# Masked products, two features to a strip: five blocks of pair products in layer 1 where there were eight

## The chip, the cores and the metric

The kernel runs on the 8 cores of one Trainium2 chip. Each core takes 256 of the 2048 samples, in two tiles of 128, and no core waits for another. The time is the device time of the slowest core, in microseconds (us).

## The reference, cut to what matters

For each sample there are 27 vectors of 128 numbers: the dense features and one row out of each of 26 tables. The kernel computes the products of all pairs of these vectors (above the diagonal, 351 of them), and puts them with the dense features through three layers.

```python
combined = jnp.concatenate([dense_features[:, None, :], sparse_features], axis=1)   # (B, 27, 128)
interactions = jnp.einsum('bfd,bgd->bfg', combined, combined)
z = jnp.concatenate([dense_features, interactions[:, _TRIU_I, _TRIU_J]], axis=1)    # 128 + 351
h = jnp.concatenate([z, r_dense_features], axis=1)                                   # 607 columns
h = jnp.maximum(h @ W_top1 + b_top1, 0.0)                                            # 607 x 512
h = jnp.maximum(h @ W_top2 + b_top2, 0.0)                                            # 512 x 256
y = h @ W_top3                                                                       # 256 x 1
```

## The kernel before

**Gathering the features.** 14 tables are gathered row by row on the POOL queue (L338), turned on TensorE (PE) by `turn(k)` (L400; four transposes, two in each tile's last) and copied into `feats` by ScalarE's (ACT's) `turn_move(k)` (L591). The other 12 are read whole and picked with one-hot products (`whole`, `high`, `low`, L366 to L388). The engines' orders are written out by hand at the end of each block; PE's is L502 to L554, ACT's L632 to L686, that of VectorE (DVE) L762 to L807.

**Pieces.** Whole tables and weights come through a ring of six stage buffers on the SP queue (`load_piece`, L290). A value is split in a high and a low part, so that two or three fp32r products give the precision of fp32: ACT rounds the piece (`piece_high`, L565), DVE subtracts (`piece_low`, L709). The weights of layer 1 are four pieces of two blocks (1024 columns), numbers NO to NO+3, the dense ones first; W2 is a fifth.

**The products.** For tile t, `gram_quarter(t, 0..3)` (L416) computes a 26 x 26 matrix per sample, four samples at a time in four strips of 32 rows. Each quarter is moved from PSUM to `products_sb` by `gram_move(n)`: even quarters by ACT (L607), odd ones by DVE (L728).

**The sort.** `sort_pairs(t)` (L429, L432) brings the samples to the columns again: for each output strip j and each strip s of samples it takes the products of the features j, j+4, ... with one matmul against an identity. The result is seven blocks of 32 samples per strip: strip j of block c holds the 26 products of feature 4c+j+1, of which the weights use those below the diagonal. As the 26th feature ends in the middle of a block, strips 2 and 3 have a second, 32 column matmul (L432). A matmul on fp32 data is two records in the trace.

**Layer 1.** `split_pairs(t)` rounds the seven blocks out of PSUM to `z_high` (ACT L615 and DVE L737, half of the samples each), then DVE makes `z_low` (L745, L746). `layer1(t)` (L464) then adds up 23 products of 128 x 128 by 128 x 512: 3 for the dense block, which need no sort, then 14 with `z_high`, then 6 with `z_low`. In tile 0 they are issued in parts, with the last two transposes of tile 1 between them, and after them come the products of tile 1:

```python
layer1(0, PAIRS_HIGH)
layer1(0, 4)
turn(6)
layer1(0, 8)
turn(7)
layer1(0)
gram_quarter(1, 0)
```

`gram_quarter(1, 0)` waits for the move of `turn(7)`. Tile 1's dense products run ahead of `sort_pairs(1)`, and `layer2_low(0)` between its sort and the rest of `layer1(1)`.

Of the kernel before, what the change touches and what calls it, by code (L numbers as in the profile page):

```python
# [28 lines left out]
F32 = mybir.dt.float32  # L29
F32R = mybir.dt.float32r  # L30
I32 = mybir.dt.int32
# [29 lines left out]
def build_tower(nc, dense, ids, onehot_ids, tables, w1, w2, b2, w3, y_out):  # L61
# [29 lines left out]
    FULL = PC - 1  # L91
    KC = PC + 1
    assert SLOTS - 1 - QUAD * FULL == QUAD // 2
# [12 lines left out]
    BY_ACT = QUARTERS // 2  # L106
    GROUP_SLOTS = [len(range(j, NG, QUAD)) for j in range(QUAD)]
    LAST_ROW = STRIP * (QUAD - 1) + NG

# [3 lines left out]
    with ExitStack() as ctx:  # L113
# [34 lines left out]
        products_sb = sb("products_sb", [P, RUNS, NG])  # L148
# [9 lines left out]
        ident = sb("ident", [P, P])  # L158
# [29 lines left out]
        cleared = sem("cleared")  # L188
# [13 lines left out]
        gram_out_act = sem("gram_out_act")  # L202
        gram_out_dve = sem("gram_out_dve")
# [3 lines left out]
        z_last_ready = sem("z_last_ready")  # L207
# [19 lines left out]
        W1_CHUNKS = [KC - 2] + list(range(0, KC - 2, 2))  # L227
        for c in W1_CHUNKS:
            pieces.append((w1[c:c + 2].rearrange("c p n -> p c n"), w1_high[:, c:c + 2, :], w1_low[:, c:c + 2, :]))
        DENSE_PIECE = NO  # L230
        W2_PIECE = len(pieces)
# [5 lines left out]
        def landed(n):  # L237

            return 32 if n < NO else 16
# [5 lines left out]
        def w1_parts_made(c):  # L245

            return parts_made(NO + W1_CHUNKS.index(c - c % 2))

        def staged(n):
            p, a, b = pieces[n][0].shape  # L250
            return stage[0:p, n % STAGES, 0:a * b].rearrange("p (a b) -> p a b", b=b)
# [5 lines left out]
        def quarter_products(quarter):  # L257

            src = gram[:, quarter, 0:QUARTER_RUNS * NG].rearrange("p (i g) -> p i g", g=NG)
            return products_sb[:, quarter * QUARTER_RUNS:(quarter + 1) * QUARTER_RUNS, :], src  # L260
# [14 lines left out]
        def sorted_pairs(rows, strips, chunks):  # L275

            return gram[rows, strips, chunks.start * RUNS:chunks.stop * RUNS].rearrange("p s (c i) -> p s c i", i=RUNS)

        def z_part(z, rows, t, strips, chunks):

            return z[rows, chunks, t * P:(t + 1) * P].rearrange("p c (s i) -> p s c i", s=QUAD)[:, strips]
# [4 lines left out]
        def _(sp):  # L286
# [3 lines left out]
            def load_piece(n):  # L290
# [20 lines left out]
            for n in range(NO, len(pieces)):  # L311
                load_piece(n)
                if n == DENSE_PIECE:
                    sp.dma_start(second[:, :], w1[KC]).then_inc(second_in, 16)
# [7 lines left out]
        def _(pool):  # L322

            for k, count in enumerate(ROW_COUNTS):
                pool.iota(minus_first_i[:, k:k + 1], pattern=[[0, 1]], base=0,
                          channel_multiplier=-count).then_inc(numbers_made, 1)
            pool.memset(ident[:, :], 0.0).then_inc(ident_zero, 1)
            pool.wait_ge(ident_zero, 1)
            pool.affine_select(out=ident[:, :], in_=ident[:, :], compare_op=ALU.not_equal, fill=1.0,
                               base=0, pattern=[[-1, P]], channel_multiplier=1).then_inc(ident_ready, 1)  # L330
# [13 lines left out]
        def _(pe):  # L344
# [91 lines left out]
            products = [(z_high, w1_high, PC), (z_high, w1_low, PC), (z_low, w1_high, PC)]  # L436
# [9 lines left out]
            def layer1(t, count=len(products)):  # L446
# [3 lines left out]
                for k in range(first, layer1_made[t]):  # L450
# [4 lines left out]
                    if t == 0 and PAIRS_HIGH <= k < PAIRS_LAST and c % 2 == 0 and w is w1_high:  # L455
# [4 lines left out]
                    if k == PAIRS_LAST:  # L460
                        pe.wait_ge(z_last_ready, 2 * (t + 1))
# [95 lines left out]
        def _(act):  # L557
# [36 lines left out]
            def dense_parts():  # L594
# [4 lines left out]
                act.copy(z_high[:, PC, :], dense_t[:, :]).then_inc(dense_high_ready, 1)  # L599

            def gram_move(n):
                act.wait_ge(gram_ready, n + 1)
                t, quarter = divmod(n, QUARTERS)
                if t > 0:
                    act.wait_ge(sorted_ready, t)
                to, src = quarter_products(quarter)
                act.copy(to, src).then_inc(gram_out_act, 1)  # L607

            def split_pairs(t):

                act.wait_ge(sorted_ready, t + 1)
                if t == 0:
                    act.wait_ge(cleared, 3)
                rows, strips, chunks = slice(0, LAST_ROW), slice(0, QUAD // 2), slice(0, PC)
# [249 lines left out]
```

## Time and profile before

| | us |
|---|---|
| median of 3 runs | 96.21 (96.19 to 97.87) |
| the profiled execution: device time | 95.64 |
| its span (slowest core, core 3) | 93.8 |
| spans of the eight cores | 86.7 to 93.8 |
| PE busy, of the span | 72.8 (78%) |
| DVE / ACT / POOL busy | 47.4 / 37.9 / 31.7 |
| DMA: 11.56 MB, mean | 123 GB/s |

PE is busy for most of the span; the rows below say which of its stretches follow each other without a wait, and what it waits for in the others. Matmuls overlap, so a mean duration of one is longer than the distance between two.

### The profile page before, as it was taken

What the parts mean: (1) busy time and instruction counts of PE and PEld (TensorE: products, weight loads), DVE (VectorE), ACT (ScalarE), POOL (GpSimd) and SP (SyncE); (2) the same over time, 40 slices, a digit from 0 to 9 for tenths busy, and PEclk for the clock granted to TensorE, in tenths of its full rate; (3) what the DMA queues carried; (4) which work ended last, traced back from release to release, by engine and by line L of the source; (5) the groups of instructions that cost most, each with busy time, mean ns of one, the idle gap of its engine ahead of it and who ended that gap; (6) DMA issues with size and microseconds to landing.
All of it is one profiled execution on the core that took longest, in us unless ns stands there. A gap on an engine that the chain in (4) does not pass through costs nothing.

```text
span 93.8 us, 2203 instructions; the slowest of 8 cores (86.7 to 93.8 us)
## 1 busy us (share of the span) xinstructions
PE 72.8 (78%) x931; PEld 59.9 (64%) x931; DVE 47.4 (50%) x115; ACT 37.9 (40%) x69; POOL 31.7 (34%) x36
## 2 busy tenths in 40 slices
PE   0068989653999999879995949339999939999881
PEld 0057859523787988679884938227787738578570
DVE  1879908974051992076397590663940221082040
ACT  6050639004931736320958485904642610020511
POOL 3777887881586008710777400000000000000000
PEclk9999999995559999999999999975579999999999
DMA  0799999999995799799836850000000000000000
GB/s 8 87 253 236 209 223 217 226 225 229 243 267 147 178 230 230 169 230 375 241 58 203 220 183 11 0 0 7 0 0 0 7 0 7 7 0 0 0 0 0
DMA packets 5011, 11.56 MB, mean 123 GB/s; under 512 B 1119, under 2 KB 1902, under 8 KB 5002
## 3 DMA queue, kind: packets, MB, share of 16 engines
q1 hardware_dynamic: 4106, 9.59, 40.5%
q0 software_dynamic: 896, 1.84, 9.4%
q8 instruction: 7, 0.11, 0.5%
q14 instruction: 2, 0.02, 0.1%
HBM read 11.42 MB, written 0.00 MB: 122 GB/s over the span
## 4 chain that ended last, share of the span: by engine, by line
PE 66%; issue 13%; DMA 8%; DVE 4%; ACT 4%; SPq 3%; DVEq 0%
PE acc L366 16%; PE acc L464 13%; PE acc L379 9%; PE acc L388 8%; DMA stage<-tbl 8%; PE turned L400 4%; PE gram L416 4%; PE gram L429 4%; DVE w_low L709 3%; PE acc L492 2%; PE gram L353 1%; SPq L298 1%; ACT w_high L565 1%; ACT table_high L565 1%; PE turned L475 1%
## 5 line engine op out<-in xcount | busy, mean ns | idle before, releaser
L338 POOL DMA_INDIRECT rows<-tbl,idx x28 | 30.9, 1102 | 20.2 <-PE turned L400 12.8
L366 PE MATMUL acc<-onehot_whole,stage 125*128 125x256 f32 x72 | 20.5, 450 | 0.7 <-DMA stage<-tbl 0.7
L366 PEld LDWEIGHTS acc<-onehot_whole,stage 125*128 125x128 f32 x72 | 16.3, 232 | 4.6 <-DMA stage<-tbl 1.0
L709 DVE TENSOR_TENSOR table_low<-stage,table_high 125x1024 fp32r<-125x1024 f32 x8 | 9.7, 1217 | 10.1 <-issue 8.3
L700 DVE TENSOR_SCALAR onehot<-onehot_row 128x512 fp32r<-128x512 f32 x32 | 11.3, 423 | 2.5 <-ACT onehot_row L576 2.5
L565 ACT CAST table_high<-stage 125x1024 fp32r<-125x1024 f32 x8 | 8.4, 1052 | 10.1 <-issue 7.2
L591 ACT COPY feats<-turned 128x512 f32<-128x512 f32 (+1 forms) x8 | 8.1, 1006 | 9.5 <-PE turned L400 8.4
L379 PE MATMUL acc<-onehot,table_high 125*128 125x256 f32 x64 | 9.5, 294 | 2.7 <-issue 2.2
L585 ACT COPY feats<-acc 128x128 f32<-128x128 f32 (+1 forms) x16 | 7.1, 553 | 9.1 <-issue 3.5
L700 DVE TENSOR_SCALAR onehot_whole<-onehot_row 128x256 f32<-128x256 f32 x36 | 8.0, 294 | 5.4 <-PE acc L366 2.5
L379 PEld LDWEIGHTS acc<-onehot,table_high 125*128 125x128 f32 x64 | 8.1, 190 | 3.6 <-issue 2.6
L388 PE MATMUL acc<-onehot,table_low 125*128 125x256 f32 x64 | 8.6, 284 | 0.9 <-issue 0.9
L388 PEld LDWEIGHTS acc<-onehot,table_low 125*128 125x128 f32 x64 | 8.0, 192 | 1.1 <-issue 1.1
L416 PE MATMUL gram<-feats 128*26 128x26 f32 x512 | 5.5, 192 | 4.1 <-issue 4.1
L709 DVE TENSOR_TENSOR w_low<-stage,w_high 128x1024 fp32r<-128x1024 f32 x5 | 6.0, 1222 | 4.4 <-ACT w_high L565 4.3
L416 PEld LDWEIGHTS gram<-feats 128*26 128x26 f32 x512 | 4.9, 103 | 5.2 <-issue 5.2
L400 PE MATMUL turned<-ident,rows 128*128 128x128 f32 x28 | 5.7, 308 | 2.6 <-issue 2.6
L464 PE MATMUL acc<-w_high,z_high 128*128 128x512 f32 x16 | 7.6, 476 | 0.1
L353 PE MATMUL gram<-onehot_id,pick 12*128 12x256 f32 x12 | 3.4, 388 | 5.0 <-ACT onehot_id L636 5.0
L464 PE MATMUL acc<-w_low,z_high 128*128 128x512 f32 x16 | 7.0, 437 | 0.0
L353 PEld LDWEIGHTS gram<-onehot_id,pick 12*128 12x128 f32 x12 | 2.3, 250 | 5.9 <-issue 5.8
L565 ACT CAST w_high<-stage 128x1024 fp32r<-128x1024 f32 x5 | 5.2, 1060 | 1.7 <-issue 1.7
(62 smaller groups left out, 70.4 us busy)
## 6 DMA issues: line engine op xcount, KB each, us to landing
stage<-tbl SPq DMA_DIRECT2D x10, 480.0 KB
stage<-w SPq DMA_DIRECT2D x5, 512.0 KB, 5.8
stage<-tbl SPq DMA_DIRECT2D x2, 600.0 KB
rows<-tbl,idx POOLq DMA_INDIRECT x28, 5.6
h<-w SPq DMA_DIRECT2D x1, 256.0 KB, 4.5
stage<-tbl SPq DMA_DIRECT2D x10, 20.0 KB
dense_t<-dense SPq DMA_DIRECT2D x1, 128.0 KB
w_all<-w SPq DMA_DIRECT2D x1, 128.0 KB
```

The source lines that it names most:

```text
L338: pool.indirect_dma_start(out=rows[:, x, :], out_offset=None, in_=tables[f], in_offset=bass.IndirectOffsetOnAxis(ap=idx[:, t, f:f + 1], ax ...
L366: last = pe.matmul(acc[:, g % 2, 0:S], lhsT=staged(n)[:, c, :], rhs=onehot_whole[0:RP, c, :], start=(c == 0), stop=(c == RC_OF[n] - 1))
L379: pe.matmul(acc[:, g % 2, j * S:(j + 1) * S], lhsT=pieces[n][1][:, c, :], rhs=onehot[0:RP, SPLIT.index(g) % ONEHOT_RING, j, c, :], start=( ...
L388: last = pe.matmul(acc[:, g % 2, j * S:(j + 1) * S], lhsT=pieces[n][2][:, c, :], rhs=onehot[0:RP, SPLIT.index(g) % ONEHOT_RING, j, c, :], ...
L400: last = pe.transpose(turned[:, k % 2, j * P:(j + 1) * P], rows[:, x, :], ident[:, :])
L416: last = pe.matmul(gram[STRIP * s:STRIP * s + NG, quarter, i * NG:(i + 1) * NG], lhsT=sample[:, 0:NG], rhs=sample[:, 1:SLOTS], start=True, ...
L464: done = pe.matmul(layer1_out[t], lhsT=z[:, c, t * P:(t + 1) * P], rhs=w[:, c, :], start=(k == 0), stop=(k == len(products) - 1))
L565: act.copy(pieces[n][1], staged(n)).then_inc(piece_high_ready, 1)
L585: act.copy(slot_columns(t, 1 + NX + n, k), src[:, :, t, :, :]).then_inc(onehot_out, 1)
L591: act.copy(slot_columns(t, 1 + q * QUAD, n), turned[:, k % 2, 0:n * P].rearrange("p (x s i) -> p x s i", x=n, s=QUAD)).then_inc(turned_out, 1)
L700: last = dve.tensor_scalar(to, onehot_row[:, g % ONEHOT_RING, 0:k, :], float(c), None, ALU.is_equal)
L709: dve.tensor_sub(low, staged(n), high).then_inc(piece_ready, 1)
```

## The change

- DVE multiplies each quarter of the products by a mask when it moves it (`gram_move`, now all four quarters and none on ACT), so that products above the diagonal become zero. The mask, and two further columns of `products_sb` (zeros and the row of the bias), are made at the start of the kernel by two more POOL iotas and seven small DVE instructions; three DVE memsets of spare rows go.
- Rows that the mask frees take the products of another feature: `sort_pairs` adds the features 9 to 12 at rows 16 and up of block 0, and the features 1 to 8 at rows 24 and up of blocks 1 and 2. Each pair of strips has three matmuls of 128, 32 and 64 columns that add up in PSUM; shifting is done by taking another window of a wider identity.
- Layer 1 has four blocks of pairs and one of dense features: 3 + 8 + 4 = 15 products per tile. `split_pairs` handles 4 blocks of 128 rows in place of 7.
- The weights of layer 1 are three pieces (blocks 3 and dense; 1 and 2; 0). The host still lays them out as before, so each strip is fetched from the blocks it needs: 3, 8 and 8 DMAs in place of one each for four pieces.
- The hand-written order is else as it was; `layer1(0, 4)` and `layer1(0, 8)` now hold all the 12 pair products of tile 0, and the last `layer1(0)` is empty.

```diff
-    FULL = PC - 1
-    KC = PC + 1
+    ZC = 4
+    KC = ZC + 1
+    FIRST_G, LAST_G = 1 + 3 * QUAD, SLOTS - 1
...
+        W1_PIECES = [slice(3, 5), slice(1, 3), slice(0, 1)]
...
+        def w1_loads(n):
+            to = staged(n)
+            if n == DENSE_PIECE:
+                flat = w1.rearrange("c p n -> (c p) n")
+                return [(to[0:P - STRIP, 0, :], w1[PC - 1, 0:P - STRIP]),
+                        (to[P - STRIP:P, 0, :], flat[P - STRIP + 1:P + 1]),
+                        (to[:, 1, :], w1[PC])]
+            big, small, rows = (slice(4, 6), slice(0, 2), 24) if n == DENSE_PIECE + 1 else (slice(3, 4), slice(2, 3), 16)
+            loads = []
+            for j in range(QUAD):
+                for chunks, first, count in ((big, 0, rows), (small, rows, STRIP - rows)):
+                    loads.append((to[STRIP * j + first:STRIP * j + first + count],
+                                  w1[chunks, STRIP * j:STRIP * j + count].rearrange("c f n -> f c n")))
+            return loads
...
+                elif n < W2_PIECE:
+                    for to, source in w1_loads(n):
+                        sp.dma_start(to, source).then_inc(piece_in[n], 16)
...
             def sort_pairs(t):
-                pe.wait_ge(gram_out_act, BY_ACT * (t + 1))
-                pe.wait_ge(gram_out_dve, BY_ACT * (t + 1))
+                pe.wait_ge(gram_out, QUARTERS * (t + 1))
+                def pick_rows(s, down):
+                    return wide_ident[STRIP * s:STRIP * s + NG, STRIP * (s + 1) - down:STRIP * (s + 2) - down]
                 for j in range(QUAD):
                     for s in range(QUAD):
                         src = products_sb[STRIP * s:STRIP * s + NG, :, :].rearrange("p i g -> p g i")
-                        pick_rows = ident[STRIP * s:STRIP * s + NG, STRIP * s:STRIP * (s + 1)]
                         to = gram[STRIP * j:STRIP * (j + 1), s, :]
-                        last = pe.matmul(to[:, 0:GROUP_SLOTS[j] * RUNS], lhsT=pick_rows, rhs=src[:, j:NG:QUAD, :],
-                                         start=True, stop=True)
-                        if GROUP_SLOTS[j] == FULL:
-                            last = pe.matmul(to[:, FULL * RUNS:PC * RUNS], lhsT=pick_rows,
-                                             rhs=src[:, QUAD * FULL + j - QUAD // 2, :], start=True, stop=True)
+                        pe.matmul(to[:, 0:4 * RUNS], lhsT=pick_rows(s, 0), rhs=src[:, FIRST_G - 1 + j::QUAD, :],
+                                  start=True, stop=False)
+                        pe.matmul(to[:, 0:RUNS], lhsT=pick_rows(s, 16), rhs=src[:, 2 * QUAD + j, :],
+                                  start=False, stop=False)
+                        last = pe.matmul(to[:, RUNS:3 * RUNS], lhsT=pick_rows(s, 24), rhs=src[:, j:2 * QUAD:QUAD, :],
+                                         start=False, stop=True)
                 last.then_inc(sorted_ready, 1)
...
-            products += [(z_high, w, c) for c in range(FULL) for w in (w1_high, w1_low)]
-            PAIRS_LAST = len(products)
-            products += [(z_high, w1_high, FULL), (z_high, w1_low, FULL)]
+            products += [(z_high, w, c) for c in (3, 1, 2, 0) for w in (w1_high, w1_low)]
             PAIRS_LOW = len(products)
-            products += [(z_low, w1_high, c) for c in range(FULL)]
+            products += [(z_low, w1_high, c) for c in (3, 1, 2, 0)]
...
             piece_high(NO + 2)
-            gram_move(0)
-            piece_high(NO + 3)
-            gram_move(2)
             split_pairs(0)
             turn_move(5)
-            piece_high(NO + 4)
+            piece_high(W2_PIECE)
...
-                dve.tensor_copy(to, src).then_inc(gram_out_dve, 1)
+                mask = below[:, :].unsqueeze(1).to_broadcast([P, QUARTER_RUNS, NG])
+                dve.tensor_mul(to[0:LAST_ROW], src[0:LAST_ROW], mask[0:LAST_ROW]).then_inc(gram_out, 1)
...
             piece_low(NO + 2)
-            gram_move(1)
-            piece_low(NO + 3)
-            gram_move(3)
+            dve.wait_ge(mask_made, 3)
+            for quarter in range(QUARTERS):
+                gram_move(quarter)
             split_pairs(0)
...
-            gram_move(5)
+            gram_move(QUARTERS)
+            gram_move(QUARTERS + 1)
             split_h1(0)
-            gram_move(7)
+            gram_move(QUARTERS + 2)
+            gram_move(QUARTERS + 3)
             split_pairs(1)
```

## Rows read from the trace of the kernel before

**Rows 1.** View of the cores: span and mean granted TensorE clock.

```profile
core 3: 93.8 us, clock 0.927
...
core 7: 86.7 us, clock 0.961
```

**Rows 2.** Chain that ended last, core 3: start, us, what.

```profile
57.47 0.70 ACT feats L591
...
58.39 1.07 ACT w_high L565
...
59.48 1.21 DVE w_low L709
...
60.91 1.22 DVE w_low L709
...
62.55 1.02 PE gram L429 x10
...
64.70 3.28 PE acc L464 x7
...
71.03 1.84 PE acc L464 x8
```

**Rows 3.** Groups by line and shape: xcount, busy us, mean ns of one.

```profile
L716 DVE TENSOR_TENSOR stage<-stage,h 128x512 f32<-128x512 f32 x1 | 0.7, 682 | 0.0
L746 DVE TENSOR_TENSOR z_low<-gram,z_high 122x384 fp32r<-122x384 f32 x4 | 2.2, 558 | 0.1
L745 DVE TENSOR_TENSOR z_high<-gram,z_high 58x64 fp32r<-58x64 f32 x4 | 0.9, 228 | 0.1
L737 DVE CAST z_high<-gram 122x448 fp32r<-122x448 f32 x2 | 1.2, 624 | 6.5 <-PE gram L432 6.5
```

**Rows 4.** The sort's matmuls, same view.

```profile
L429 PE MATMUL gram<-products_sb,ident 26*32 26x192 f32 x32 | 3.8, 527 | 0.0
L429 PE MATMUL gram<-products_sb,ident 26*32 26x224 f32 x32 | 2.4, 591 | 1.9 <-DVE products_sb L728 1.9
L432 PE MATMUL gram<-products_sb,ident 26*32 26x32 f32 x32 | 2.2, 240 | 0.0
```

**Rows 5.** Timeline of core 3, the move of the last transposes.

```profile
71.06 0.64 ACT L591 COPY feats<-turned 128x256 f32<-128x256 f32 x1 [1.07 <-PE turned L400]
...
72.80 1.29 PE L416 MATMUL gram<-feats 128*26 128x26 f32 x128
```

**Rows 6.** Timeline of PE on core 3: two waits inside the products.

```profile
59.73 0.34 PE L416 MATMUL gram<-feats 128*26 128x26 f32 x18 [1.23 <-issue]
...
60.00 0.66 PE L400 MATMUL turned<-ident,rows 128*128 128x128 f32 x4
...
76.58 1.11 PE L416 MATMUL gram<-feats 128*26 128x26 f32 x107 [1.63 <-issue]
```

**Rows 7.** Core 3 by windows: us, busy (xcount) of PE, PEld, DVE, ACT, POOL, PE clock.

```profile
64.60:68.90 4.30, 4.30 (x17) 3.49 (x13) 3.88 (x9) 2.44 (x4) 0.00 (x0) 0.50 0.00 0
59.72:74.96 15.24, 13.33 (x252) 10.41 (x252) 7.28 (x15) 6.76 (x12) 0.00 (x0) 0.78 0.01 2
```

**Rows 8.** Core 7 by windows, around its first products of layer 1.

```profile
58.00:60.00 2.00, 2.00 (x7) 1.61 (x6) 1.78 (x5) 1.91 (x3) 0.00 (x0) 0.50 0.00 0
60.00:62.00 2.00, 2.00 (x12) 1.69 (x11) 1.89 (x4) 1.18 (x2) 0.00 (x0) 0.97 0.00 0
```

**Rows 9.** Core 5 by windows, the first products of tile 1's layer 1.

```profile
74.00:76.00 2.00, 2.00 (x8) 1.40 (x6) 0.00 (x0) 0.00 (x0) 0.00 (x0) 0.50 0.00 0
```

**Rows 10.** Timeline of the SP queue on core 3: issues of weight pieces.

```profile
39.94 10.63 SPq L301 DMA_DIRECT2D stage<-w  x4
```

**Rows 11.** DMA issues: count, KB each, median us from issue to landing.

```profile
stage<-w SPq DMA_DIRECT2D x5, 512.0 KB, 5.8
```

**Rows 12.** Timeline of DVE on core 3, the start.

```profile
4.21 1.34 DVE L767 MEMSET z_low<- 32x1536 f32 x1 [0.27 <-issue]
6.17 1.10 DVE L700 TENSOR_SCALAR onehot_whole<-onehot_row 128x256 f32<-128x256 f32 x5 [0.61 <-ACT onehot_row L576]
```

More of the change, by code:

```diff
@@ L90, in build_tower @@
     PC = pair_chunks(SLOTS)
[L91 to L93 removed]
+    ZC = 4
+    KC = ZC + 1
+    FIRST_G, LAST_G = 1 + 3 * QUAD, SLOTS - 1
+    assert PC == 7 and LAST_G == FIRST_G + 3 * QUAD + 1
     H1, H2 = w1.shape[2], w2.shape[1]
@@ L105, in build_tower @@
     QUARTER_RUNS = RUNS // QUARTERS
-    BY_ACT = QUARTERS // 2
-    GROUP_SLOTS = [len(range(j, NG, QUAD)) for j in range(QUAD)]
     LAST_ROW = STRIP * (QUAD - 1) + NG
+    BIAS_ROW = NG - 1
     STAGES, TABLE_RING, ONEHOT_RING = 6, 3, 2
@@ L147, in build_tower @@
         w3_all = sb("w3_all", [P, H2])
-        products_sb = sb("products_sb", [P, RUNS, NG])
+        products_sb = sb("products_sb", [P, RUNS, NG + 2])
+        strip_row_i = sb("strip_row_i", [P, 1], I32)
+        strip_row = sb("strip_row", [P, 1])
+        column_i = sb("column_i", [P, NG], I32)
+        column = sb("column", [P, NG])
+        below = sb("below", [P, NG])
+        is_bias = sb("is_bias", [P, 1])
         z_high = sb("z_high", [P, KC, S], F32R)
@@ L226, in build_tower @@
                            table_high[0:RP, slot, :, :], table_low[0:RP, slot, :, :]))
-        W1_CHUNKS = [KC - 2] + list(range(0, KC - 2, 2))
-        for c in W1_CHUNKS:
-            pieces.append((w1[c:c + 2].rearrange("c p n -> p c n"), w1_high[:, c:c + 2, :], w1_low[:, c:c + 2, :]))
+        W1_PIECES = [slice(3, 5), slice(1, 3), slice(0, 1)]
         DENSE_PIECE = NO
+        for chunks in W1_PIECES:
+            pieces.append((None, w1_high[:, chunks, :], w1_low[:, chunks, :]))
         W2_PIECE = len(pieces)
@@ L245, in w1_parts_made @@
         def w1_parts_made(c):
-            return parts_made(NO + W1_CHUNKS.index(c - c % 2))
+            return parts_made(NO + [n for n, chunks in enumerate(W1_PIECES) if chunks.start <= c < chunks.stop][0])
         def staged(n):
-            p, a, b = pieces[n][0].shape
+            p, a, b = (pieces[n][1] if pieces[n][0] is None else pieces[n][0]).shape
             return stage[0:p, n % STAGES, 0:a * b].rearrange("p (a b) -> p a b", b=b)
@@ L259, in quarter_products @@
             src = gram[:, quarter, 0:QUARTER_RUNS * NG].rearrange("p (i g) -> p i g", g=NG)
-            return products_sb[:, quarter * QUARTER_RUNS:(quarter + 1) * QUARTER_RUNS, :], src
+            return products_sb[:, quarter * QUARTER_RUNS:(quarter + 1) * QUARTER_RUNS, 0:NG], src
         def h1_blocks(t, step):
@@ L273, in turned_step, with sorted_pairs, z_part @@
             return layer1_turned[t][step][:, 0:width * P].rearrange("p (m b) -> p m b", b=P)
[L275 to L281, printed above, removed]
+        def sorted_pairs(strips):
+            return gram[:, strips, 0:ZC * RUNS].rearrange("p s (c i) -> p s c i", i=RUNS)
+        def z_part(z, t, strips):
+            return z[:, 0:ZC, t * P:(t + 1) * P].rearrange("p c (s i) -> p s c i", s=QUAD)[:, strips]
         block = ctx.enter_context(nc.Block())
@@ L313, in _ @@
                 if n == DENSE_PIECE:
-                    sp.dma_start(second[:, :], w1[KC]).then_inc(second_in, 16)
+                    sp.dma_start(second[:, :], w1[PC + 1]).then_inc(second_in, 16)
             sp.dma_start(b2_row[:, :], b2).then_inc(small_in, 16)
@@ L598, in dense_parts @@
                          dense_t[:, :].rearrange("p (t s i) -> p t s i", t=TILES, s=QUAD)).then_inc(dense_in_feats, 1)
[L599 to L607, printed above, removed]
+                act.copy(z_high[:, ZC, :], dense_t[:, :]).then_inc(dense_high_ready, 1)
             def split_pairs(t):
                 act.wait_ge(sorted_ready, t + 1)
-                if t == 0:
-                    act.wait_ge(cleared, 3)
-                rows, strips, chunks = slice(0, LAST_ROW), slice(0, QUAD // 2), slice(0, PC)
-                act.copy(z_part(z_high, rows, t, strips, chunks), sorted_pairs(rows, strips, chunks)).then_inc(z_high_act, 1)
+                strips = slice(0, QUAD // 2)
+                act.copy(z_part(z_high, t, strips), sorted_pairs(strips)).then_inc(z_high_act, 1)
             def relu1(t):
@@ L711, in add_second @@
             def add_second():
-                dve.wait_ge(piece_in[DENSE_PIECE], 16)
+                dve.wait_ge(piece_in[DENSE_PIECE], landed(DENSE_PIECE))
                 dve.wait_ge(second_in, 16)
@@ L764, in _ @@
             dve.memset(ones_f[:, :], 1.0).then_inc(ones_made, 1)
-            dve.memset(z_high[P - STRIP:P, 1:PC, :].bitcast(F32), 0.0).then_inc(cleared, 1)
-            dve.memset(z_high[P - STRIP:P, 0, :].bitcast(F32), 1.0).then_inc(cleared, 1)
-            dve.memset(z_low[P - STRIP:P, 0:FULL, :].bitcast(F32), 0.0).then_inc(cleared, 1)
+            dve.memset(products_sb[:, :, NG:NG + 1], 0.0).then_inc(mask_made, 1)
+            dve.wait_ge(rows_numbered, 2)
+            dve.tensor_scalar(strip_row_i[:, :], strip_row_i[:, :], STRIP - 1, None, ALU.bitwise_and).then_inc(rows_made, 1)
+            dve.tensor_copy(column[:, :], column_i[:, :]).then_inc(rows_made, 1)
+            dve.wait_ge(rows_made, 2)
+            dve.tensor_copy(strip_row[:, :], strip_row_i[:, :]).then_inc(rows_made, 1)
+            dve.wait_ge(rows_made, 3)
+            dve.tensor_scalar(below[:, :], column[:, :], strip_row[:, 0:1], None, ALU.is_ge).then_inc(mask_made, 1)
+            dve.tensor_scalar(is_bias[:, :], strip_row[:, :], float(BIAS_ROW), None, ALU.is_equal).then_inc(rows_made, 1)
+            dve.wait_ge(rows_made, 4)
+            dve.tensor_copy(products_sb[:, :, NG + 1:NG + 2], is_bias[:, :].unsqueeze(1).to_broadcast([P, RUNS, 1])).then_inc(mask_made, 1)
             ones(0)
```

55 lines of the change are left out of this document (24 added, 31 removed).

## The prediction

> **What bounds the kernel now.** I read the cores first: core 3 ends last, 7 us after core 7 [rows 1], so what counts is core 3's own order of work. Then its chain of waits from the end of the gathering. It runs ACT's move of a transpose, ACT's rounding of the third weight piece, DVE's subtraction of that piece, DVE's subtraction of the fourth, and only then the sort at 62.55 [rows 2]. The products had ended at 60.07 (their last 18 records ran 0.34 us from 59.73 on) and PE's transposes behind them at 60.66 [rows 6], so here PE waits for the weights' preparation on ACT and DVE. From 62.55 on PE itself is the chain: the sort, layer 1 from 64.70, tile 1's products from 72.80 [rows 5], its sort and its layer 1. Next, by windows, the clock that PE was granted: 0.50 (1.2 GHz) for the first 4.3 us of layer 1 on core 3 [rows 7], about half as long on core 7 [rows 8]. On core 3 the first seven products, at 0.50, take 3.28 us, 0.47 each; the last eight, at full clock (2.4 GHz), 1.84, 0.23 each [rows 2].
>
> **Layer 1, tile 0.** 23 products become 15. In time, what goes is the last part, eight products at full clock: -1.84 us [rows 2]. But they were also the cover of `turn(7)`. ACT moves its transposes from 71.06 to 71.70, and tile 1's products, which wait for that move, begin at 72.80 behind the eight products [rows 5]. Without them PE is free at 71.03 and can go on at 71.70 plus a signal of some 0.1 (an estimate; on the chain ACT's rounding ends at 59.46 and DVE starts at 59.48, and PE loads weights first): a new wait of 0.8 us. Nothing stands between, so it is lower only if the move is faster.
>
> **Start of the sort, tile 0.** The fourth piece goes, and the third is one block of 512 columns. ACT still starts it at 58.39, behind the move of `turn(4)`. Its 1.07 us for 1024 columns become some 0.56, half and a little more. DVE's 1.21 become 0.68, the time of L716 on 512 columns [rows 2, 3]. Then come four masked moves. Two DVE instructions that subtract out of PSUM, 64 columns in 228 ns and 384 in 558, give 1.03 ns per column, so 0.38 us for 208 columns. Before, the sort began 0.42 after the last subtraction's end at 62.13, for one move and the signal. So now 58.39 + 0.56 + 0.03 + 0.68 + 3 x 0.38 + 0.42 = 61.2, against 62.55: -1.3 us. The bounds: -1.75, where PE itself is the limit (its transposes end at 60.66 [rows 6]), and 0, if the weights come late. On that, SP: the last four weight pieces are issued from 39.94 to 50.57, nearly all of it waiting for buffers, and a piece lands 5.8 us after its issue [rows 10, 11]. 3 + 8 + 8 DMAs are 15 more than before, at some 0.4 us each 6 us of issuing, but they begin at 39 and end near 47.3; landed by 53, they are there when ACT comes to the third piece at 58.39. W2 is queued behind them and has to wait for its buffer until about then anyway.
>
> **The two sorts.** 24 matmuls per tile become 48, with the same 3,584 columns. The trace of before shows no chain of three on one strip, so I bound it. The sort now lasts 2.15 us, from 62.55 to layer 1 at 64.70 [rows 2]. Floor: columns alone count, +0. Ceiling: records alone count, its 48 become 96, +2.15. Between: from 32 to 192 columns a record grows from 240 to 527 ns [rows 4], 1.8 ns per column, so one of 128 takes 0.41 and one of 64 takes 0.30. I add up the records of one strip of samples over the four output strips. Before: 4 x 0.591 + 4 x 0.527 + 4 x 0.240 = 5.4 us, of which 2.15 were seen, a share of 0.40, since output strips run beside each other. After: 8 x 0.41 + 8 x 0.24 + 8 x 0.30 = 7.6 us; times 0.40 is 3.0, +0.9 per tile. I take that value, as it is by the rows of these very instructions, and nothing for the slightly longer stride of `products_sb`.
> The Trainium skill has a rule that speaks against this part (TensorEngine Tiling (Array Packing), Instruction Overhead): a matmul carries some 60 cycles of overhead, so that one of a single column lasts as long as one of 60. By that page, as an estimate, 48 more records a tile at 25 ns (60 cycles at 2.4 GHz) would be +1.2 us where I have +0.9, and the whole sum -2.0; no row here isolates that overhead.
>
> **Layer 1, tile 1.** Again eight products fewer, at full clock: -1.84. Ahead of them `split_pairs` rounds 256 columns in place of 448; L737 takes 624 ns for 448 [rows 3], and with 1.03 ns per column 0.43 for 256: -0.2, as it stands on the path between the sort and these products. The low parts are two subtractions of 256 columns, 0.43 each; they are done some 1.3 us after the sort, and the products that need them come behind eight others (1.84 us) that start about 0.5 after it: covered.
>
> **What I cost at nothing.** The mask: DVE's memsets end at 5.55 and its next work waits for ACT until 6.17 [rows 12]; seven small instructions take less than the three memsets did, and POOL's iotas lie ahead of its wait for the indices. ACT's four moves fewer are off the path. Tile 1's moves, now all on DVE: the last follows its quarter by 0.4 us, while PE has layer 2's high products and three dense ones, some 2 us, before the second sort; without that cover it would cost 0.4. PE's waits inside the products, 1.23 and 1.63 us [rows 6], end at no semaphore. Between them lie 252 matmul and 252 load records [rows 7], which with a few waits make 512 instructions. So they look like the supply of instructions. The change adds 80 records per tile, which in tile 1 moves the wait from the third quarter to the end of the fourth; I leave its length as it is.
>
> **Sum** on core 3: -1.3 + 0.9 - 1.84 + 0.8 + 0.9 - 0.2 - 1.84 = -2.6 us. The profiled execution took 95.64 (a span of 93.8 and 1.8 around it), so it would take 93.0. The median of the runs is 0.6 higher; from it, 93.6, 2.7% less. What a measurement of this kernel can tell from no change is about 2%, a time of 94.3.
>
> **Rivals.**
> (a) The sort is bound by its columns: +0 in place of +0.9 per tile, 91.8. For it: the columns are the same. Against: six records in a row on one strip must follow each other, where there were two or four.
> (b) The clock comes back sooner. If core 3's slow stretch in layer 1 is like core 7's [rows 7, 8], some 2.2 us shorter, five products cost 0.23 in place of 0.47: -1.2, 92.4. For it: PE's idle time ahead of the sort shrinks from 1.9 to 0.6 us. Against: core 3 held 0.50 through 4.3 us of unbroken work, so what comes before need not set it.
> (c) The clock falls in tile 1. On core 5 the stretch of the dense products there ran at 0.50 [rows 9]. With eight products fewer and 0.8 us more idle time ahead this is likelier; if it reaches the twelve products that are left, they cost 0.24 more each: +2.9, 96.5.
> (d) The sort starts no earlier (the strips of weights land late, or DVE's four moves in a row are slower than reckoned): +1.3, 94.9.
> (e) Slower than before: records on one strip overlap neither each other nor those of other output strips. The 7.6 us worked out above then stand in full in each sort, +4.6 over my value, and the time is 93.6 + 2 x 4.6 = 102.8. It turns the sign from +2.2 per tile on, and passes 2% at +3.2. Against: in the sort of before the same sum was 2.5 times what was seen.
> That the products aren't removed is no rival: their list is plain in the code.
>
> **How the numbers follow.** The forecast, 93.6, with 92.6 to 94.7 for the uncertainty of the sort alone: 0.47. (a) 0.14, (b) 0.10, (c) 0.13, (d) 0.08, (e) 0.08. The range takes in (a), most of (c) and, from 93.6, the sort's ceiling (+1.25 per tile): 91.7 to 96.1. Faster by over 2%: three quarters of the forecast, (a) and (b), 0.59. Within 2%: the rest of it, (c) and (d), 0.33. Slower: (e), 0.08.
>
> **What would show it.** 15 products of layer 1 per tile, of 0.23 or 0.47 us each. A wait of PE of about 0.8 us for ACT's last move, ahead of tile 1's products. A sort in tile 0 that begins 1.2 us after the products' end, not 2.5. Some 3.0 us from its first record to layer 1, not 2.15. The 1.6 us wait late in tile 1's fourth quarter. I am wrong if the sort falls outside 2.15 to 4.3 us, if ACT waits for the weights' DMAs at the third piece, or if the granted clock over layer 1 of the slowest core differs from before.

## The result and the profile after

The changed kernel takes 104.87 us (median of 10 runs, 103.01 to 107.78) against 96.2 (10 runs, 94.61 to 97.87): 1.087 times the time before, with a 95% interval of 1.074 to 1.100. The ratio compares only executions in the faster of two states that the chip shows (the medians stand at 1.090), while the ratios of the experiments below are of all runs and would read, by the faster state alone (one or two such runs of before), e1 0.946, e2 1.122, e3 0.936, e4 1.177, e5 0.984, e6 0.959, e7 0.971 and e8 1.019. The prediction, 93.6 us (91.7 to 96.1), was wrong in sign and size; the nearest of its rivals is (e), put at 102.8 with a chance of 0.08. The profiled execution took 103.65 us.

The cores of the kernel after. All are later than before, and core 3 again ends last; it answers to [rows 1]:

```profile
core 3: 101.9 us, clock 0.881
core 4: 97.8 us, clock 0.895
```

The chain that ended last, core 3 of the kernel after (start, us, what), which answers to [rows 2]:

```profile
59.26 0.34 PE gram L446 x18
59.60 0.59 PE turned L430 x4
...
68.32 3.28 PE acc L494 x7
71.60 0.85 PE turned L430 x4
72.45 2.68 PE acc L494 x8
75.14 0.23 PE turned L430 x2
75.39 0.63 ACT feats L621
76.07 1.29 PE gram L446 x84
...
79.00 1.24 issue
...
90.70 1.15 PE acc L528 x4
91.85 4.11 PE acc L494 x12
```

Layer 1 has its 15 products, and the eight that went are gone; but from the transposes' end (60.19) to the first product (68.3) there are 8 us, and again 8 us before 90.70. That is the sort. Its groups by line and shape, for both tiles together (xcount, busy us, mean ns of one), to be read beside [rows 4]:

```profile
L461 PE MATMUL gram<-products_sb,wide_ident 26*32 26x128 f32 x64 | 15.3, 407 | 0.0
L465 PE MATMUL gram<-products_sb,wide_ident 26*32 26x64 f32 x64 | 13.2, 293 | 0.0
L463 PE MATMUL gram<-products_sb,wide_ident 26*32 26x32 f32 x64 | 9.5, 237 | 0.0
```

One record is as long as was estimated from [rows 4] (0.41, 0.30, 0.24 us). What is new is the first number behind the bar: 64 records of 128 columns keep PE busy for 15.3 us, 0.24 each. As each is 0.407 us long, only 1.7 of them are under way at a time (64 x 0.407 / 15.3); before, 32 records of 527 ns took 3.8 us, 0.12 each, 4.4 at a time.

The timeline of the kernel after on core 3 (start, us, engine, line) shows how they are strung, and the move of the weights ahead of them:

```profile
57.64 0.64 ACT L595 CAST w_high<-stage 128x512 fp32r<-128x512 f32 x1
58.31 0.69 DVE L724 TENSOR_TENSOR w_low<-stage,w_high 128x512 fp32r<-128x512 f32 x1 [2.67 <-ACT w_high L595]
58.92 1.21 DVE L744 TENSOR_TENSOR products_sb<-gram,below 122x208 f32<-122x208 f32 x4
...
60.19 0.62 PE L461 MATMUL gram<-products_sb,wide_ident 26*32 26x128 f32 x2
60.63 0.24 PE L463 MATMUL gram<-products_sb,wide_ident 26*32 26x32 f32 x1
60.64 0.42 PE L461 MATMUL gram<-products_sb,wide_ident 26*32 26x128 f32 x1
...
60.88 0.41 PE L461 MATMUL gram<-products_sb,wide_ident 26*32 26x128 f32 x1
...
61.12 0.42 PE L461 MATMUL gram<-products_sb,wide_ident 26*32 26x128 f32 x1
...
61.59 0.41 PE L461 MATMUL gram<-products_sb,wide_ident 26*32 26x128 f32 x1
...
68.25 0.80 PE L494 MATMUL acc<-w_high,z_high 128*128 128x512 f32 x1
```

A new pair of strips (a block of 32 rows by 32 columns of the array) comes on at 60.64, 61.12, 61.59, each time as the third record of the one before starts (the first of its 32 column records, 60.63): one each 0.477 us, which is the distance its own two records of 128 columns take (0.24 each). 16 blocks by 0.477 are 7.6 us, and the last block's remaining records make it 8.06.

Stages of core 3, worked out from the starts of the first and last instruction of each in the two timelines, and in that of the first experiment (e1, below), in us:

| stage | before | after | forecast for the difference | measured | e1 |
|---|---|---|---|---|---|
| start of tile 0's products, from the span's start | 55.56 | 54.82 | 0 | -0.74 | 55.56 |
| those products, first to last | 4.32 | 4.59 | 0 | +0.27 | 4.49 |
| last product to the sort | 2.67 | 0.78 | -1.3 | -1.89 | 0.90 |
| sort, tile 0 | 2.07 | 8.06 | +0.9 | +5.99 | 1.53 |
| layer 1 to tile 1's products | 8.17 | 7.82 | -1.84 + 0.8 | -0.35 | 5.14 |
| tile 1's products to its sort | 7.10 | 6.71 | 0 | -0.39 | 6.94 |
| sort, tile 1 | 2.32 | 7.85 | +0.9 | +5.53 | 1.52 |
| from there to the end | 11.56 | 11.17 | -1.84 - 0.2 | -0.39 | 9.56 |

The differences add up to +8.0, which is what the span grew by. The sorts alone are +11.5; the two shares of layer 1, which should have given back 3.1, gave 0.7. The granted clock says why. Windows of core 3 after: us, then busy time of PE, PEld, DVE, ACT, POOL, then PE's clock and the DMA's share and GB/s; the two sorts and the two shares of layer 1 behind them:

```profile
60.20:68.20 8.00, 8.00 (x96) 6.41 (x96) 0.00 (x0) 0.00 (x0) 0.00 (x0) 0.52 0.01 2
68.20:74.20 6.00, 6.00 (x17) 4.79 (x17) 3.15 (x7) 3.35 (x4) 0.00 (x0) 0.51 0.01 3
82.80:90.60 7.80, 7.80 (x97) 5.92 (x96) 0.00 (x0) 0.00 (x0) 0.00 (x0) 0.82 0.01 2
90.60:95.60 5.00, 5.00 (x17) 4.08 (x16) 1.55 (x5) 0.37 (x1) 0.00 (x0) 0.60 0.00 0
```

PE was granted 0.50 (1.2 GHz) soon after the sort began and kept it through most of layer 1. The first seven products take 3.28 us, just as in [rows 2], but the eight behind the transposes still take 2.68 where eight at full clock took 1.84. The sort hardly depends on this clock: 8.06 us at a mean of 0.52, 7.85 at 0.82.

### The profile page after: what moved, and what is told of

It reads as the page before. It is cut to its first block, busy times and chain, and to the rows that moved or that the text cites. A ratio compares the mean times of both kernels' runs of the same rounds, so it can differ in the third digit from the quotient of the medians.

```text
span 101.9 us, 2375 instructions; the slowest of 8 cores (97.8 to 101.9 us)
## 1 busy us (share of the span) xinstructions
PE 82.6 (81%) x1011; PEld 68.2 (67%) x1011; DVE 43.3 (42%) x118; ACT 34.8 (34%) x64; POOL 31.9 (31%) x38
## 3 DMA queue, kind: packets, MB, share of 16 engines
q0 software_dynamic: 896, 1.84, 8.4%
## 4 chain that ended last, share of the span: by engine, by line
PE 75%; issue 12%; DMA 6%; ACT 4%; SPq 1%; DVE 0%; DVEq 0%
PE acc L396 16%; PE acc L494 11%; PE acc L409 8%; PE acc L418 8%; PE gram L461 6%; PE gram L465 6%; DMA stage<-tbl 6%; PE gram L446 5%; PE turned L430 4%; PE gram L463 4%; PE acc L522 2%; ACT feats L621 2%; PE acc L528 2%; PE gram L383 1%; PE turned L505 1%
## 5 line engine op out<-in xcount | busy, mean ns | idle before, releaser
L461 PE MATMUL gram<-products_sb,wide_ident 26*32 26x128 f32 x64 | 15.3, 407 | 0.0
L465 PE MATMUL gram<-products_sb,wide_ident 26*32 26x64 f32 x64 | 13.2, 293 | 0.0
L715 DVE TENSOR_SCALAR onehot<-onehot_row 128x512 fp32r<-128x512 f32 x32 | 11.5, 427 | 2.5 <-ACT onehot_row L606 2.5
L463 PEld LDWEIGHTS gram<-products_sb,wide_ident 26*32 26x32 f32 x64 | 8.9, 140 | 3.2
L463 PE MATMUL gram<-products_sb,wide_ident 26*32 26x32 f32 x64 | 9.5, 237 | 0.0
L750 DVE CAST z_high<-gram 128x256 fp32r<-128x256 f32 x2 | 0.8, 425 | 17.9 <-PE gram L465 17.9
L635 ACT CAST z_high<-gram 128x256 fp32r<-128x256 f32 x2 | 0.7, 373 | 22.4 <-PE gram L465 22.4
```

The lines of the kernel that those rows point to most:

```text
L461: pe.matmul(to[:, 0:4 * RUNS], lhsT=pick_rows(s, 0), rhs=src[:, FIRST_G - 1 + j::QUAD, :], start=True, stop=False)
L463: pe.matmul(to[:, 0:RUNS], lhsT=pick_rows(s, 16), rhs=src[:, 2 * QUAD + j, :], start=False, stop=False)
L465: last = pe.matmul(to[:, RUNS:3 * RUNS], lhsT=pick_rows(s, 24), rhs=src[:, j:2 * QUAD:QUAD, :], start=False, stop=True)
L715: last = dve.tensor_scalar(to, onehot_row[:, g % ONEHOT_RING, 0:k, :], float(c), None, ALU.is_equal)
```

## The experiments

Three theories of why the sort is slow were set against each other. N: each record has a cost of its own, so that twice as many cost more. A: adding into the same columns of PSUM makes a record wait for the one before. Q: records enter PE in the order of the program, a block can only take so many ahead, and one that can take no more holds everything queued behind it, also what is meant for idle blocks. Times of kernels with a ratio are the quotient of medians, each with the kernel before run on the same chip (95.69 us, 92.48 to 96.16, for e1 to e4; 94.53, 92.19 to 96.18, for e5 to e8; 95.4, one run, for e10 and e11).

**e1, the three parts outside.** The same 48 matmuls in another order: all first parts, then all second, then all third. `pick` issues one of the three matmuls just as the change has it.

```diff
-                for j in range(QUAD):
-                    for s in range(QUAD):
...
+                for part, j, s in [(part, j, s) for part in range(3) for j in range(QUAD) for s in range(QUAD)]:
+                    src = products_sb[STRIP * s:STRIP * s + NG, :, :].rearrange("p i g -> p g i")
+                    last = pick(part, j, s, src, gram[STRIP * j:STRIP * (j + 1), s, :])
```

> The changed kernel with one edit: the sort's three kinds of matmul become the outer loop (all 16 of 128 columns, then all 16 of 32, then all 16 of 64), so that the matmuls that follow each other lie on different strips. Same 48 matmuls, same columns, same additions. Theory A (adding): a matmul that adds to columns waits until the one before has written them; between two of one strip there are now 15 others, so by A too it falls to about 3. Theory N (number): each of 96 records costs 83 ns wherever it stands; by N the sort stays at 8 us and the kernel at 104 to 105.

Measured: 89.68 us (87.5 to 90.31, 5 runs), 0.937 of before, and every run below every run of before. The sort lasts 1.53 and 1.52 us. Its groups in e1 have the same records, and a tenth to a seventh of the busy time:

```profile
L461 PE MATMUL gram<-products_sb,wide_ident 26*32 26x128 f32 x64 | 1.5, 401 | 0.1
L461 PE MATMUL gram<-products_sb,wide_ident 26*32 26x32 f32 x64 | 1.4, 224 | 0.0
L461 PE MATMUL gram<-products_sb,wide_ident 26*32 26x64 f32 x64 | 1.4, 284 | 0.0
```

Windows of e1's core 3, PE alone in the first line: us, PE busy (xcount), clock, and the DMA's two numbers. Then all engines over the sort, and over layer 1:

```profile
60.94:61.08 0.14, 0.12 (x16) 1.00 0.40 117
...
60.95:62.48 1.53, 1.52 (x96) 1.14 (x96) 0.00 (x0) 0.00 (x0) 0.00 (x0) 1.00 0.04 11
62.48:67.62 5.14, 4.43 (x26) 3.38 (x21) 3.14 (x7) 4.10 (x6) 0.00 (x0) 1.00 0.01 3
```

All 16 blocks have their first record under way within 0.14 us. Neither the number of records nor their length can be what costs 8 us: N is out. And with the short sort the clock stays at 1.00 on this core in this execution (87.5 us, the fastest of the five), so that layer 1 gets down to 5.14 us.

**e2, no adding.** The order of the changed kernel; every part overwrites its columns, so that the sums of the features are left out.

```diff
-                                  start=True, stop=False)
+                                  start=True, stop=True)
...
-                                  start=False, stop=False)
+                                  start=True, stop=True)
...
-                                         start=False, stop=True)
+                                         start=True, stop=True)
```

> The changed kernel, its order of matmuls untouched, but each of the sort's matmuls overwrites its columns where two of three added to them (the sums of two features are left out, so layer 1 gets other numbers). By A (a matmul that adds waits for the write of the one before) the sort falls to about 3 us. By Q (third load on one strip holds the queue) and by N (cost per record) it stays at 8.0.

Measured: 103.78 us, 1.085 of before; the sorts take 8.01 and 7.89. A is out.

**e3, the first part only.** The second and third parts are left out, and with them the features 1 to 12 of layer 1.

```diff
-                        pe.matmul(to[:, 0:RUNS], lhsT=pick_rows(s, 16), rhs=src[:, 2 * QUAD + j, :],
-                                  start=False, stop=False)
-                        last = pe.matmul(to[:, RUNS:3 * RUNS], lhsT=pick_rows(s, 24), rhs=src[:, j:2 * QUAD:QUAD, :],
-                                         start=False, stop=True)
```

> The changed kernel with the sort's matmuls of 32 and of 64 columns left out (the features 1 to 12 are left out of layer 1). Each strip then has two records in a row, as most strips had before the change. By Q, no load waits for a place, and the 16 matmuls run side by side: sort 1.0 to 1.5 us. By N, 32 records at 83 ns: 2.7 us. By A (the second record of an fp32 matmul adds to the first in every kernel) about 1.5. The rest of the change stands bare here: both sorts about 6.7 us shorter than in the changed kernel, 90 to 92 us in all.

Measured: 86.58 us, 0.905 of before, and less than the 90 to 92 expected; the sorts take 0.65 and 0.66, and core 3's mean clock is 0.980 where the change has 0.881. The records of 128 columns, 15.3 us busy in the change, are 1.5 us busy here: they run beside each other, as in e1, when a block has no others in a row behind them. So the other 64 records cost 0.9 us in e1's order and 7.3 in that of the change.

**e4, the kernel before, split.** Nothing of the change; each pair of strips has three matmuls in a row in place of one or two, with the same columns.

```diff
-                        last = pe.matmul(to[:, 0:GROUP_SLOTS[j] * RUNS], lhsT=pick_rows, rhs=src[:, j:NG:QUAD, :],
-                                         start=True, stop=True)
+                        groups = src[:, j:NG:QUAD, :]
+                        cuts = [0, 4, 5, 7] if GROUP_SLOTS[j] == PC else [0, 4, 6]
+                        for first, end in zip(cuts, cuts[1:]):
+                            last = pe.matmul(to[:, first * RUNS:end * RUNS], lhsT=pick_rows, rhs=groups[:, first:end, :],
+                                             start=True, stop=True)
```

> The kernel before with one edit: each of the sort's matmuls of 224 or 192 columns is cut, at the same place in the order, into pieces of 128, 32 and 64 (or 128 and 64) columns, so that each strip has three matmuls in a row as after the change; nothing is added up, no mask, layer 1 has its 23 products. By Q both sorts grow from 2.1 us to about 8, and the kernel from 96 to 107 or 108 us, more if PE's clock falls with it. By A (nothing is added up) the sorts stay at 2 to 3 us, 96 to 98. By N (96 records) 8 us too.

Measured: 110.31 us (108.33 to 111.4, 4 runs), 1.153 of before. Its groups of 128 columns, and the windows of its first sort and the layer 1 behind it, on core 1:

```profile
L432 PE MATMUL gram<-products_sb,ident 26*32 26x128 f32 x64 | 15.8, 414 | 1.3 <-DVE products_sb L731 1.3
```

```profile
62.55:70.80 8.25, 8.25 (x97) 6.63 (x97) 0.00 (x0) 0.00 (x0) 0.00 (x0) 0.50 0.01 2
70.80:78.90 8.10, 8.10 (x31) 6.37 (x29) 4.16 (x9) 4.17 (x5) 0.00 (x0) 0.73 0.01 2
```

The kernel before, with no mask, no shifted identity and no new weights, has the same slow sort as soon as six records follow each other on a block. The loss is in the order of the sort and in nothing else of the change.

**e5, e10 and e11: how many blocks take turns.** The edit is the one of e1 with another list: in e5 the parts lie between the output strips and the strips of samples, so four blocks with four row strips take turns; in e10 four blocks of one row strip; in e11 two.

```diff
-                for part, j, s in [(part, j, s) for part in range(3) for j in range(QUAD) for s in range(QUAD)]:
+                for part, j, s in [(part, j, s) for j in range(QUAD) for part in range(3) for s in range(QUAD)]:
...
+                for part, j, s in [(part, j, s) for s in range(QUAD) for part in range(3) for j in range(QUAD)]:
...
+                for part, j, s in [(part, j, s) for j in range(QUAD) for half in range(2) for part in range(3) for s in (2 * half, 2 * half + 1)]:
```

> The changed kernel; the sort's loops are output strip, part, strip of samples, so that matmuls on one strip stand four apart instead of one after the other or sixteen apart. Theory Q (a strip that cannot take the next load holds the loads of all that stand behind) expects four strips at work at once instead of one: per output strip two records of 128 columns one after the other, 0.24 us each, and two of 32, so 0.5 to 0.65 us, and a sort of 2.1 to 2.9 us, kernel 91 to 93. If instead the order only matters by how often PE changes its row strip, this order changes it as often as the parts outermost do, and the sort takes 1.5 us.

> The changed kernel; the sort's loops are strip of samples (32 rows of the array), part, output strip (32 columns): the twelve matmuls on one strip of rows stand together, and those on one 32 x 32 block stand four apart, as in the order output strip, part, strip of samples, whose sort took 2.45 us. If the place that waits is that of a 32 x 32 block, the sort takes about 2.5 us again. If it is that of a strip of rows, all the four blocks of it wait for each other, and the sort is near 8 us.

> The changed kernel; the sort's matmuls are issued for two strips of samples in turn (128 and 128 columns, 32 and 32, 64 and 64), so that two blocks of the array alternate. If a block with six records ahead of it holds everything behind and only those blocks work whose turn it is, two work at a time, and the sort takes half of 8.0 us, 4.0; one at a time gave 8.0, four 2.45. If two in turn are enough to keep the queue moving, 2.5 or less. If the order only counts by what stands directly behind, also 2.5.

Measured: e5 90.96 us (one run; 0.962 of before), e10 91.14 (one; 0.955), e11 96.33 (95.86 and 96.79; 1.010). PE's timeline on core 3 has each first sort in one line, its 96 records in a row; first e5, then e10, then e11:

```profile
60.72 2.56 PE L461 MATMUL gram<-products_sb,wide_ident 26*32 26x128 f32 x96
```

```profile
60.76 2.52 PE L461 MATMUL gram<-products_sb,wide_ident 26*32 26x128 f32 x96
```

```profile
57.96 4.35 PE L461 MATMUL gram<-products_sb,wide_ident 26*32 26x128 f32 x96
```

To the first product of layer 1 these are 2.49, 2.45 and 4.28 us. One block at a time gives 8.06, two about half of it, four less than a third, sixteen 1.53. That e5 and e10 are equal says that what is held is the single block: whether the four share their rows or their columns of the array makes no difference.

**e7, two in a row, then one.** As e1, but the parts of 128 and 64 columns stand together: four records in a row on a block, and the 32 columns after all of them.

```diff
+                for part, j, s in [(part, j, s) for parts in ((0, 2), (1,)) for j in range(QUAD) for s in range(QUAD) for part in parts]:
```

> The changed kernel; the sort first issues for each strip the matmuls of 128 and of 64 columns one after the other, then in a second round those of 32. Each strip has four records in a row, as two output strips had in the kernel before, never six. Strict Q (a third load in a row on one strip holds the queue, as it waits for the first matmul) expects about 16 x 0.48 us for the first round, a sort near 8 us. Q with room for some waiting instructions per strip (before, four records in a row ran beside other strips) expects 1.5 to 2.2 us. Theory N (cost per record) was already out at 1.5 us for the same 96 records.

Measured: 89.4 us (89.05 and 89.74), 0.946 of before. PE's timeline on core 3:

```profile
60.89 2.27 PE L461 MATMUL gram<-products_sb,wide_ident 26*32 26x128 f32 x96
```

Four records in a row don't stop the others as six do: the sort lasts 2.20 us, 0.7 longer than e1's, not 6.5. So Q in its strict form, where a third load in a row already holds the queue (near 8 us), is out: a block has room for some records beyond the one that runs. No run varied that room by itself, but the starts fit two limits. In the change the next block comes on when four of the six records are left, one running and three waiting. In e7, with four on each block, eight blocks start at once, 32 records, and the ninth only 0.42 us after the first. The windows of the sort's PE records on core 3 show no new one in the second 0.1 us (us, PE busy (xcount), clock, the DMA's two numbers):

```profile
60.89:61.00 0.11, 0.11 (x8) 1.00 0.00 0
61.00:61.10 0.10, 0.10 (x8) 1.00 0.00 0
```

Before, twelve blocks start at once, eight with two records and four with four, 32 again; in e1 and e8, with two on each, all sixteen do. That a queue holds the records is read from these orders and starts; the queue itself is in no trace.

**e8, the kernel before with its 32 column matmuls last.** If four in a row cost a little, before has some of that too: its strips 2 and 3 have four.

```diff
-                        if GROUP_SLOTS[j] == FULL:
...
+                for rest in (False, True):
...
+                            elif GROUP_SLOTS[j] == FULL:
```

> The kernel before with only the sort's order changed: the 32 column matmuls of output strips 2 and 3 come after all others instead of each behind its own. If the sort of before was itself held by strips with four records in a row (its last output strip began 1 us late), it falls from 2.1 us to 1.1 to 1.4 and the kernel to 94 to 95 (twice 0.7 to 1.0 us; PE is on the chain at both sorts). If not, the sort stays at 2.1.

Measured: 94.1 us (93.44 to 94.43, 4 runs), 0.995 of before, no difference that can be told. The sort itself, PE's timeline on core 3:

```profile
63.63 1.09 PE L431 MATMUL gram<-products_sb,ident 26*32 26x224 f32 x32 [0.79 <-DVE products_sb L730]
64.42 0.68 PE L434 MATMUL gram<-products_sb,ident 26*32 26x32 f32 x16
```

From 63.63 to the first product it lasts 1.41 us, where before had 2.07 on the same core: the two records more in a row cost about the 0.7 that e7 showed.

**e6, the last transposes earlier.** e1, and one step in the order of PE: the four products with the low parts move behind `turn(7)`, to cover the wait for its move.

```diff
             turn(6)
-            layer1(0, 8)
+            layer1(0, 4)
             turn(7)
             layer1(0)
             gram_quarter(1, 0)
```

> The first experiment's kernel (parts of the sort outermost) with one more edit: the transposes of turn(7) stand four products before the end of tile 0's layer 1 instead of behind it. If the new wait of 1.1 us between those transposes and tile 1's products is the wait for ACT's move that the prediction priced at 0.8, four products of 0.23 cover 0.9 of it: 0.8 to 0.9 us less than the first experiment, 88.8. If tile 1's products are held by something else that ends then (instructions, layer 1's last result), the time stays at 89.7.

Measured: 88.39 us (87.88 to 89.09, 5 runs), 0.935 of before, every run below every run of before. PE's timeline on core 0, which held full clock here in both kernels, first e1:

```profile
63.08 0.38 PE L430 MATMUL turned<-wide_ident,rows 128*128 128x128 f32 x2
64.17 1.29 PE L446 MATMUL gram<-feats 128*26 128x26 f32 x128 [0.71 <-ACT feats L620]
```

and e6:

```profile
61.42 0.38 PE L430 MATMUL turned<-wide_ident,rows 128*128 128x128 f32 x2
61.55 1.16 PE L493 MATMUL acc<-w_high,z_low 128*128 128x512 f32 x4
62.65 1.29 PE L446 MATMUL gram<-feats 128*26 128x26 f32 x128
```

The wait of 0.71 is gone, and the stretch from layer 1's first product to tile 1's falls from 5.15 to 4.34 us. In the time of the slowest core it can't be told from e1 (0.935 and 0.937, on two chips). Of the kernels that leave nothing out, it has the lowest median; it beats both kernels.

## Why the prediction was wrong, point by point

**The sorts: the step that failed.** "+0.9 per tile" measured +6.0 and +5.5. What failed is the factor of 0.40. It was read off a kernel whose blocks have two or four records in a row, and taken over to one with six. What a block lets pass beside it is no constant share: with four in a row the sort takes 2.20 us (e7), with six 8.06 in the change and 8.24 in e4. That the 7.6 us of summed records come within 0.5 us of this is luck: they are the 24 records of one strip of samples, each at its full length, with the four strips of samples beside each other. The trace has all 16 blocks one after the other, and the records of one block closer than their length (0.24 us apart where they last 0.41). In [rows 4] nothing warns of this. But the start of that sort does show how the 0.40 came about, windows of PE on core 3 before:

```profile
62.54:62.66 0.12, 0.11 (x12) 0.12 (x22) 0.50 0.00 0
```

12 matmul records and 22 loads were under way in the first 0.12 us, on twelve blocks. The question to ask was what lets the later ones pass the first, and whether six in a row on one block would still let them. Rival (a) named the six in a row as a point against it and the forecast then gave them a share of 0.40 all the same.

**Rival (e)** had the size, by the same lucky 7.6 us per sort, but only half the mechanism. It let the four strips of samples run beside each other, and here they wait too; and the waiting belongs to this order, not to the records: in e1 the same 96 overlap to 1.53 us. Its argument against, that the same sum had been 2.5 times what was seen, was the weak one, as it too was a reading of the short rows.
The Trainium skill (TensorEngine Tiling (Array Packing), Key Properties) has the tiles of the array load and multiply independently of each other; the trace of e1 agrees (16 blocks under way within 0.14 us), while in the order of the change the blocks come on one each 0.477 us. The section Instruction Overhead of the same page of the Trainium skill, some 60 cycles per matmul, taken in the prediction as a price per record, would be 96 x 25 ns = 2.4 us for a sort's records one behind the other, an estimate; e1 measures 1.53, 16 ns each, and the change 83 ns each (8.0 / 96), so as a price per record the measurements decide against it here. The Trainium skill gives it there as the latency of one matmul, which no run here isolates.

**The clock: rival (c) came with (e), and (b) went the other way.** The prediction took [rows 7] over unchanged, and named a clock that differs over layer 1 as one of the points that would make it wrong. In the change core 3 is at 0.50 from 60.5 to 74.1, through the sort and nearly all of layer 1, and again in tile 1 from 87.8 to 94.6. That is near the place of (c) but not its reason: the clock fell inside the second sort, behind dense products that ran at 1.00. Against e1 on the same core this costs 7.82 - 5.14 = 2.7 us in tile 0, and 11.17 - 9.56 = 1.6 behind the second sort. It is the second term of the loss, and it hid what the removed products give. A stretch at 0.50 by the first sort or behind it is nothing new: all eight cores of before have one, of 3.4 to 6.9 us. What goes with the slow sort is its length, 6.9 to 13.7 us on all eight cores of the change and 10.2 to 13.7 on those of e4, and a second one of 6.8 to 13.7 us by the second sort on all eight cores of both; in e1 four cores have a first one, of 3.4 us, and one core a second, and core 3 neither. Why it falls was not tested by itself.

**The products.** 15 per tile, as forecast. Their -1.84 and -1.84 are seen only at full clock: layer 1 of tile 0 takes 3.0 us less in e1 than before, of which 1.84 - 0.8 were the forecast and the rest, 2.0, is the clock of 0.50 that [rows 7] shows for before. Behind the second sort, at full clock in both, e1 takes 2.00 less than before (11.56 and 9.56), where 2.04 were forecast.

**The start of the sort.** -1.89 against -1.3. The bound of -1.75 was 0.14 short: its own rows, 62.55 and 60.66, differ by 1.89. ACT's 0.64 and DVE's 0.69 came near the 0.56 and 0.68 reckoned; the four masked moves took 1.21 together, 0.30 each, not 0.38, and DVE ended (60.13) just as PE's transposes did (60.19). So PE was the limit. Rival (d) fell: SP issued the 16 single weight DMAs in 7.38 us, 0.46 each against 0.4, and the third piece waited for none of them.

**The wait for `turn(7)`.** 0.8 forecast, 0.71 measured; e6 shows what its cover is worth.

**The wait inside the products** stands where it was put, at the end of tile 1's fourth quarter (79.00), 1.24 us long and not 1.63; the one in tile 0 is 1.50 long, where [rows 6] has 1.23. But the place is luck. Between the two waits now lie 380 matmul and 381 load records (59.26 to 80.20), not 252 and 252. At the old distance the wait would have come 113 matmuls into tile 1's products, in their second quarter, where PE runs through; in e3, with its 32 records per sort, the distance is 252 again and the wait comes in the third. So waits 512 instructions apart is not the rule, or not all of it, and what sets them stays open.

## What to carry to other kernels

When small matmuls run on 32 by 32 blocks of the array, write the loop so that neighbours in the program go to different blocks, and keep all matmuls of one block apart even if they add up in the same columns: here the order alone made 8.0 us into 1.5. A share of overlap measured on one pattern must not be carried over to a longer row on the same block; reckon with no overlap as the likely end unless a trace shows that length.

## What the runs showed of the hardware

For six fp32 records per block (two each of 128, 32 and 64 columns, 48 matmuls on 16 blocks) the sort takes about 8.0 us with one block at a time, 4.3 with two in turn, 2.5 with four and 1.5 with sixteen, whether four share rows or columns of the array. Four records in a row cost 0.7 us more than two (e7 against e1, before against e8), six cost 6.5. In before, e1, e7 and e8 the blocks that start at once have 32 records between them (12 blocks, 16, 8 and 16). Adding in PSUM costs nothing that shows (e2). The records' rate, 1.8 ns per column (407 less 237 ns over 96 columns), and with it the slow sort, is nearly the same at a granted clock of 0.52 and 0.82. From 60.2 to 68.2 us, core 3's first sort and, on the others, part of layer 1 too, all eight cores of the changed kernel had a mean granted clock of 0.50 to 0.64; core 3 of e1 had 1.00 through its first sort and layer 1.
